# Attention: products interleaved by head, both rows of maxima copied by ScalarE, one Exp for both heads' norm, remaining sums of |w| on GpSimd

### What is the reference?

```python
scores = einsum('bihd,bjhd->bhij', Q, K) / 8 + einsum('bihd,ijd->bhij', Q, rel_k) / 8   # rel_idx = clip(j - i, -32, 32) + 32
attn = softmax(scores)
ctx = einsum('bhij,bjhd->bihd', attn, V) + einsum('bhij,ijd->bihd', attn, rel_v)
x = layernorm(x + ctx @ Wo.T + b_o)

def weight_quant(w):                      # both feed-forward weights, 4096 x 1024
    scale = 1 / clip(mean(abs(w)), 1e-5)
    return clip(round(w * scale), -1, 1) / scale
h = silu(depthwise_conv1d(act_quant(x) @ weight_quant(w1).T))
x = layernorm(x + act_quant(h) @ weight_quant(w2).T)
```

### What does the change do?

TensorE's order in a step was S2 of both heads, both 512-column halves of P1, then the products with V of both heads. It is now, for each head in turn, S2, one half of P1, and the product with V; the products for the relative positions, the maxima and the sum of |w| come after both. ScalarE copies both rows of maxima, and VectorE's copy and its semaphore go. ScalarE writes Ln of both heads into one 128-row tile and takes one Exp over it; VectorE normalises both heads ahead of its maximum of that step. The 28 sums of |w| of VectorE become three GpSimd instructions for each tile, accumulated elementwise into `wacc`, in pieces 0 to 6, with one reduction by VectorE in piece 8; GpSimd issues its transfers and adds its band between them.

```diff
+        self.wab = at("wab", 1024, F32)
+        self.wacc = at("wacc", 1024, F32)
 ...
     def p2_free(self, e, k):
         if k >= 2:
             e.wait_ge(self.sem["p2_act"], k - 1)
-        if k - 2 in self.m_slots:
-            e.wait_ge(self.sem["m_dve"], self.m_slots[k - 2] + 1)
 ...
-    def pe_p1(self, e, g):
+    def pe_p1(self, e, g, h):
 ...
-        if g >= 2:
+        if g >= 2 and h == 0:
             e.wait_ge(s["mx"], g - 1)
 ...
-        x.then_inc(s["p1"], 1)
+        if h == 1:
+            x.then_inc(s["p1"], 1)
 ...
         for g in range(NG + 3):
-            if g < NG:
-                self.pe_s2(e, g, 0)
-                self.pe_s2(e, g, 1)
+            for hp in range(2):
+                if g < NG:
+                    self.pe_s2(e, g, hp)
                 if g + LEAD < NG:
-                    self.pe_p1(e, g + LEAD)
-                if self.f_at(g):
-                    self.pe_f(e, g // 16 + 3, g % 16 - 9)
-                if self.m_at(g):
-                    self.pe_m(e, g // 16 + 1)
-                if self.w_at(g):
-                    self.pe_wsum(e)
-            for a in self.av_items(g):
-                self.pe_av(e, a)
+                    self.pe_p1(e, g + LEAD, hp)
+                for a in self.av_items(g):
+                    self.pe_av(e, a, hp)
+            if self.f_at(g):
+                self.pe_f(e, g // 16 + 3, g % 16 - 9)
+            if self.m_at(g):
+                self.pe_m(e, g // 16 + 1)
+            if self.w_at(g):
+                self.pe_wsum(e)
 ...
     def act_m(self, e, m):
         s, k = self.sem, self.k_m[m]
         e.wait_ge(s["p2"], k + 1)
+        q = self.qmt(m, 0)
+        e.activation(self.qm[64:66, q:q + 512], self.p2(k)[64:66, :], AF.Copy)
         q = self.qmt(m, 1)
         e.activation(self.qm[0:2, q:q + 512], self.p2(k)[0:2, :], AF.Copy).then_inc(s["p2_act"], 1)
 ...
-        if n:
-            e.wait_ge(s["nrm"], 2 * n - 1 + hp)
-        e.activation(self.lnt[c, :], self.av(hp)[c, :], AF.Ln).then_inc(s["ln"], 1)
-        e.wait_ge(s["ln"], 2 * n + hp + 1)
-        e.activation(self.rc[d, :], self.lnt[c, :], AF.Exp, scale=-1.0).then_inc(s["rc"], 1)
+        e.activation(self.lnt[d, :], self.av(hp)[c, :], AF.Ln).then_inc(s["ln"], 1)
+        if hp:
+            e.wait_ge(s["ln"], 2 * n + 2)
+            if n:
+                e.wait_ge(s["nrm"], 2 * n)
+            e.activation(self.rc[:, :], self.lnt[:, :], AF.Exp, scale=-1.0).then_inc(s["rc"], 1)
 ...
         for g in range(NG):
             n, i = g // 16, g % 16
-            if i == 14 and n + 1 < NP:
-                self.dve_mrow(e, n + 1)
+            if i == 4 and n:
+                self.dve_normalise(e, n - 1, 0)
+                self.dve_normalise(e, n - 1, 1)
             if g + LEAD < NG:
                 self.dve_max(e, g + LEAD)
 ...
-            if i == 4 and n:
-                self.dve_normalise(e, n - 1, 0)
-                self.dve_normalise(e, n - 1, 1)
-            if i % 4 == 2 and w < 64 and n >= 1:
-                self.dve_abs(e, w)
-                w += 1
             if g == 16 * W_PB + 6:
                 e.wait_ge(s["w_abs"], 64)
-                e.reduce_sum(self.sw[:, 6:8], self.wsum[:, :].rearrange("p (a c) -> p a c", c=32),
-                             axis=AX).then_inc(s["w_sc"], 1)
+                e.reduce_sum(self.wsum[:, ABS_PROJ:ABS_PROJ + 1], self.wacc[:, :], axis=AX).then_inc(s["w_red"], 1)
+                e.wait_ge(s["w_red"], 1)
+                e.reduce_sum(self.sw[:, 6:7], self.wsum[:, 0:32], axis=AX)
+                e.reduce_sum(self.sw[:, 7:8], self.wsum[:, 32:ABS_PROJ + 1], axis=AX).then_inc(s["w_sc"], 1)
 ...
+            for j in range(4):
+                if w < 64:
+                    self.gp_abs(e, w)
+                    w += 1
+                if j == 2 and n + 3 < NP and n < W_PB:
+                    self.gp_rel_out(e, n + 3)
+                if j == 2 and n + 1 < NP and n < W_PB:
+                    self.gp_eband(e, n + 1)
 ...
+    def gp_abs(self, e, i):
+        s = self.sem
+        x = i - ABS_PROJ
+        w = self.wst[:, i % 2 * 1024: i % 2 * 1024 + 1024]
+        o = self.wab if x else self.wacc
+        e.wait_ge(s["w_in%d" % (i % 2)], 16 * (i // 2 + 1))
+        if x:
+            e.wait_ge(s["w_abs"], i)
+        e.tensor_scalar(o[:, :], w, 0.0, 2.0, ALU.max, ALU.mult).then_inc(s["w_pos"], 1)
+        e.wait_ge(s["w_pos"], 2 * x if x else 1)
+        if x == 0:
+            e.tensor_sub(o[:, :], o[:, :], w).then_inc(s["w_abs"], 1)
+            return
+        e.tensor_sub(o[:, :], o[:, :], w).then_inc(s["w_pos"], 1)
+        e.wait_ge(s["w_pos"], 2 * x + 1)
+        e.tensor_add(self.wacc[:, :], self.wacc[:, :], o[:, :]).then_inc(s["w_abs"], 1)
 ...
-            if i % 4 == 1 and i0 < 64 and n >= 1:
+            if i % 4 == 1 and i0 < 64:
                 self.sp_wload(e, i0, 0)
                 i0 += 1
```

More of the change, by code:

```diff
@@ L562, in pe_p1 @@
         tt = 4 * b + t
-        if j == 0:
+        if j == 0 and h == 0:
             e.wait_ge(s["kb_in%d" % (m % 3)], 32 * (m // 3 + 1))
             e.wait_ge(s["c_skew%d" % (m % 2)], 32 * (m // 2 + 1))
-        if g >= 2:
+        if g >= 2 and h == 0:
             e.wait_ge(s["mx"], g - 1)
@@ L570, in pe_p1 @@
         q = self.qmt(m, hp) + t * 128
[L571 to L581, removed]
-        x.then_inc(s["p1"], 1)
+        c0 = cc * 1024 + h * 512
+        lo_c, hi_c = max(lo, c0), min(hi, c0 + 512)
+        o = self.pss[g % 2]
+        x = e.matmul(o[:, h * 512:h * 512 + 512], self.qm[:, q:q + 128],
+                     self.kb[:, self.kbt(m, hp) + c0:self.kbt(m, hp) + c0 + 512],
+                     start=True, stop=lo_c >= hi_c)
+        if lo_c < hi_c:
+            cb = m % 2 * CBW + 96 + (hp * 4 + t) * CB + lo_c - (128 * tt - 32)
+            x = e.matmul(o[:, lo_c - cc * 1024:hi_c - cc * 1024], self.ident[:, :],
+                         self.cbuf[:, cb:cb + hi_c - lo_c], start=False, stop=True)
+        if h == 1:
+            x.then_inc(s["p1"], 1)
     def pe_s2(self, e, g, hp):
@@ L590, in pe_s2 @@
         if i == 0 and hp == 0:
-            e.wait_ge(s["m_dve"], n + 1)
             e.wait_ge(s["p2_act"], self.k_m[n] + 1)
@@ L602, in pe_s2, with pe_av @@
         x.then_inc(s["p2"], 1)
-    def pe_av(self, e, a):
+    def pe_av(self, e, a, hp):
         s, n, i = self.sem, a // 16, a % 16
@@ L608, in pe_av @@
         u = self.order(b)[i]
[L609 to L612, removed]
-                e.wait_ge(s["nrm"], 2 * n - 1 + hp)
[L614 to L620, removed]
+        if i == 0 and hp == 0:
+            e.wait_ge(s["vb_in%d" % (n % 2)], 64 * (n // 2 + 1))
+        if i == 0 and n:
+            e.wait_ge(s["nrm"], 2 * n - 1 + hp)
+        e.wait_ge(s["p2_act"], self.k_s[a, hp] + 1)
+        pt = (2 * a + hp) % NPT * 512
+        for j, (t0, t1, slot) in enumerate(self.av_parts(b, u)):
+            vt = (n % 2 * 22 + slot) * WIN + hp * 64
+            x = e.matmul(self.av(hp)[:, t0 * 128:t1 * 128], self.vb[:, vt:vt + 128],
+                         self.pt[:, pt + t0 * 128:pt + t1 * 128], start=(i == 0 and j == 0), stop=False)
+        x.then_inc(s["av"], 1)
     def pe_u(self, e, n):
@@ L643, in pe_attention @@
                 self.pe_f(e, m, q)
[L644 to L648, removed]
+        for g in range(LEAD):
+            self.pe_p1(e, g, 0)
+            self.pe_p1(e, g, 1)
+            if g == 15:
+                self.pe_m(e, 0)
         for g in range(NG + 3):
-            if g < NG:
-                self.pe_s2(e, g, 0)
-                self.pe_s2(e, g, 1)
+            for hp in range(2):
+                if g < NG:
+                    self.pe_s2(e, g, hp)
                 if g + LEAD < NG:
-                    self.pe_p1(e, g + LEAD)
-                if self.f_at(g):
-                    self.pe_f(e, g // 16 + 3, g % 16 - 9)
-                if self.m_at(g):
-                    self.pe_m(e, g // 16 + 1)
-                if self.w_at(g):
-                    self.pe_wsum(e)
-            for a in self.av_items(g):
-                self.pe_av(e, a)
+                    self.pe_p1(e, g + LEAD, hp)
[7 more added lines that the diff above has]
+                self.pe_wsum(e)
             if g >= 16 and g % 16 == 2:
@@ L788, in dve_m @@
         e.tensor_sub(bass.AP(self.mcol, 1, [[512, 128], [64, 8]]), self.nm[:, :], hi).then_inc(s["mm"], 1)
[L790 to L794, removed]
     def dve_normalise(self, e, n, hp):
@@ L798, in dve_normalise @@
         d = slice(64 * hp, 64 * hp + 64)
-        e.wait_ge(s["rc"], 2 * n + hp + 1)
+        e.wait_ge(s["rc"], n + 1)
         q0 = (n % 8) * S + (n // 8) * 512
         e.tensor_mul(self.qt[d, q0:q0 + 512], self.av(hp)[d, :], self.rc[d, :]).then_inc(s["nrm"], 1)
[L803 to L807, removed]
     def dve_attention(self, e):
@@ L815, in dve_attention @@
         self.dve_m(e, 0)
-        self.dve_mrow(e, 0)
         for g in range(16, LEAD):
             self.dve_max(e, g)
-        w = ABS_PROJ
```

(15 more changed lines are left out.)

### Where does the old version spend its time?

The page is one execution under the profiler, slowest core; times in us unless marked ns, Lnnn a source line. Parts: engine busy times, 40 slices in busy tenths (PEclk is TensorE's granted clock), DMA queues, the critical chain, the costliest instruction groups (busy, mean ns, idle before and its releaser), DMA issues.

```text
span 2311.2 us, 30938 instructions; the slowest of 8 cores (2291.4 to 2311.2 us)
## 1 busy us (share of the span) xinstructions
PE 1692.9 (73%) x8304; PEld 760.0 (33%) x8450; DVE 1546.5 (67%) x2016; ACT 984.6 (43%) x1653; POOL 495.4 (21%) x495
## 2 busy tenths in 40 slices
PE   4399338678778888888888878653758867967856
PEld 2144103233333434444443433221323323423322
DVE  6034338677777777777777774587577778678772
ACT  0012216556567777777777766100332222312300
POOL 2000011111114655555555551221000000000000
PEclk9699759788789999999999998876878989978967
DMA  9848963556558778787878874644100102103121
GB/s 160 174 134 208 255 153 93 131 138 127 131 127 180 160 160 176 180 165 168 167 172 183 165 153 80 198 137 133 54 1 19 37 19 101 37 10 110 32 106 55
DMA packets 263500, 287.91 MB, mean 125 GB/s; under 512 B 168297, under 2 KB 213354, under 8 KB 262826
## 3 DMA queue, kind: packets, MB, share of 16 engines
q1 hardware_dynamic: 233258, 239.78, 41.4%
q0 software_dynamic: 30080, 46.15, 10.9%
HBM read 200.59 MB, written 76.09 MB: 120 GB/s over the span
## 4 chain that ended last, share of the span: by engine, by line
PE 46%; DVE 22%; issue 12%; DMA 8%; SPq 6%; ACT 6%; DVEq 1%; ACTq 0%; POOL 0%; POOLq 0%
PE pss L595 9%; PE pss L575 7%; PE pss L1187 6%; DMA wst<-w_in 5%; PE pss L1204 5%; PE psm L618 4%; PE psc L618 4%; DVE mxc L761 4%; PE pss L426 3%; DVE acc L1328 2%; ACT pt L693 2%; SPq L294 2%; PE psc L1204 2%; DVE h L1306 2%; PE pss L600 1%
## 5 line engine op out<-in xcount | busy, mean ns | idle before, releaser
L693 ACT ACTIVATE pt<-pss 128x512 bf16<-128x512 f32 x1024 | 563.6, 595 | 276.9 <-PE pss L595 163.0
L761 DVE TENSOR_REDUCE mxc<-pss 128x1 f32<-128x1024 f32 x512 | 618.4, 1217 | 68.7 <-PE pss L575 65.5
L595 PE MATMUL pss<-qm,kb 128*128 128x512 bf16 x976 | 364.1, 397 | 138.3 <-ACT pt L693 76.5
L575 PE MATMUL pss<-kb,qm 128*128 128x512 bf16 x988 | 330.7, 404 | 25.1 <-DVE mxc L761 23.2
L1187 PE MATMUL pss<-xqt,w1q 128*128 128x512 bf16 x995 | 257.4, 417 | 104.7 <-DVE h L1306 102.3
L1254 ACT ACTIVATE h<-pss,cb,cw 128x512 f32<-128x512 f32 x128 | 98.7, 777 | 418.8 <-PE pss L1187 360.1
L1204 PE MATMUL pss<-w2s,xq 128*128 128x512 fp8e4 x768 | 219.0, 396 | 21.6 <-DVE y L1376 13.0
L760 DVE COPY sraw<-pss 128x192 f32<-128x192 f32 (+1 forms) x288 | 95.2, 331 | 198.7 <-PE pss L580 101.4
L595 PEld LDWEIGHTS pss<-qm,kb 128*128 128x128 bf16 x1024 | 100.7, 100 | 343.6 <-issue 302.0
L618 PE MATMUL psm<-pt,vb 128*128 128x512 bf16 (+3 forms) x694 | 207.7, 346 | 5.5 <-DVE qt L801 4.5
L618 PE MATMUL psc<-pt,vb 128*128 128x512 bf16 (+2 forms) x687 | 206.2, 348 | 4.5 <-DVE qt L801 2.9
(11 more groups left out here) (159 smaller groups left out, 2209.7 us busy)
## 6 DMA issues: line engine op xcount, KB each, us to landing
wst<-w_in SPq DMA_DIRECT2D x128, 512.0 KB, 6.0
kb<-k_d SPq DMA_DIRECT2D x64, 256.0 KB, 4.1
w2s<-w2q_d SPq DMA_DIRECT2D x32, 512.0 KB, 3.6
f_d<-fbuf POOLq DMA_DIRECT2D x64, 192.0 KB, 4.2
cbuf<-f_d POOLq DMA_DIRECT2D x64, 192.0 KB, 3.8
u_d<-pw SPq DMA_DIRECT2D x64, 192.0 KB, 5.1
xr<-x_in SPq DMA_DIRECT2D x16, 512.0 KB, 3.7
x_d<-xr SPq DMA_DIRECT2D x16, 512.0 KB, 2.6
```

The lines of the kernel that those rows point to most:

```text
L575: x = e.matmul(o[:, h * 512:h * 512 + 512], self.qm[:, q:q + 128], self.kb[:, self.kbt(m, hp) + c0:self.kbt(m, hp) + c0 + 512], start=True ...
L595: x = e.matmul(o, self.kb[:, kt:kt + 128], self.qm[:, q:q + 512], start=True, stop=not near)
L693: e.activation(self.pt[:, x % NPT * 512:x % NPT * 512 + 512], self.p2(k), AF.Exp).then_inc(s["p2_act"], 1)
L761: e.reduce_max(self.mxc[:, c:c + 1], self.pss[g % 2][:, :], axis=AX).then_inc(s["mx"], 1)
```

### How fast was the old version?

| what | value |
|---|---|
| median of 3 runs | 2316.89 us (2314.83 to 2319.97) |
| the profiled execution's span, slowest core | 2311.2 us |
| spans of the 8 cores | 2291.4 to 2311.2 us |
| TensorE busy | 1692.9 us (73%) |
| VectorE busy | 1546.5 us (67%) |
| ScalarE busy | 984.6 us (43%) |
| GpSimd busy | 495.4 us (21%) |
| mean granted TensorE clock, die 0 and die 1 | 0.883 and 0.878 |

### Faster or slower?

Change in run time: -2.3%.

The changed kernel takes 2265.11 us (median of 4 runs, 2261.53 to 2270.17) against 2318.43 us before; the ratio is 0.9774 with a 95% interval of 0.9753 to 0.9796, about 52 us less.

A forecast was written before the change was run, and what follows sets the result against it. The prediction took TensorE's stream to set attention's pace, held up by VectorE and ScalarE. Its terms, 40 + 22 + 15 = 77 us with interleaving at nothing, gave 2240 us, between 2195 and 2282 in 8 cases of 10.

The forecast's parts named there:

- The sums of |w|: Early attention pieces: taking VectorE's 28 sums away saves at most 63 us, counted as 40 for the lower clock.
- the price of the work on GpSimd: Early attention pieces: GpSimd's three instructions over 1024 columns take an estimated 5 us a tile, 20 us a piece of about 35.
- transfers have some steps of slack: Early attention pieces: GpSimd's transfers can be issued some steps later; no time was counted for them.
- The rival that the prediction named: Pieces 1 to 7: GpSimd delivers bands late and TensorE waits; with its other half, 2335 us; slower at all had chance 0.07.
- Its other half: Each piece: P1's halves further apart and VectorE's early wait for the norm cost 1.5 us; part of the 2335 us case.
- The row of maxima: Every attention piece: copying on ScalarE gains 0.7 of TensorE's 1.4 us wait, 22 us over 32 pieces.
- One Exp less: ScalarE's queue in attention, where TensorE waits for an exponential: one Exp fewer gives back 0.6 us, some 15 us in all.
- Interleaving TensorE's work by heads: Attention steps: spreads ScalarE's and VectorE's work, but no wait is clearly removed, so counted as nothing.

### Why the time fell by 52 us and not by 77

The main cause of the measured gain is ScalarE's norm: one Exp over both heads, in place of one for each. With only the norm put back the kernel loses 20 us (ratio 0.9862 against 0.9774), and the late pieces of attention (the last 22 of 31 intervals from one piece to the next) go from 676.5 to 701.3 us; with the norm kept, TensorE's order and the row's copy being as before, they take 684.1 us, where the kernel before takes 716.8, and the whole kernel keeps its gain (ratio 0.9762). The parts of the change overlap, so that their gains do not add up: without the norm 32 of the 52 us are still there. The gain that was meant to be largest, taking the sums of |w| off VectorE, added nothing to the other parts, because GpSimd, with a chain of 41 us a piece, became the limit of the same early pieces. The forecast of 77 us had four terms.

- **The sums of |w|, forecast at 40 us: the step that failed.** VectorE's cost was read rightly. It was bounded at 63 us for 28 tiles; with GpSimd's work per tile cut to its first instruction the 8 early intervals with the sums take 246.9 us, and with the sums back on VectorE 309.1, so 62 us were to be had. The 63 was cut to 40 for the lower clock of these pieces, 0.82 to 0.84, and that was not a limit of its own: with GpSimd relieved, the granted clock is 0.98. What failed is the next step, the price of the work on GpSimd, "an estimated 5 us or so a tile, 20 us a piece of about 35". It rests on a two-input addition of 768 columns, 1464 ns, which scaled by columns gives 5.9 us for three instructions, and one of the three is of another kind. The rows of the changed kernel, 340 to 700 us:

```profile
L910 POOL TENSOR_SCALAR wab<-wst 128x1024 f32<-128x1024 f32 x27 | 98.0, 3628 | 2.7 <-POOL wacc L917 2.4 <-POOL wacc L913 0.2
L917 POOL TENSOR_TENSOR wacc<-wacc,wab 128x1024 f32<-128x1024 f32 x27 | 63.4, 2349 | 3.9
L915 POOL TENSOR_TENSOR wab<-wab,wst 128x1024 f32<-128x1024 f32 x27 | 63.3, 2345 | 4.0
```

 With the gaps a tile takes 8.7 us, four of them 35 us, and with the band (2.9 us) and the two pairs of transfers (1.6 us each) 41 us. Five of the early intervals of the changed kernel are 40.5 to 41.0 us each: GpSimd's chain is the period. The next step, that GpSimd's "transfers have some steps of slack", failed with it. The issues of the bands' transfers, 440 to 700 us, before and after (in the last part the idle time in front of them):

```profile
L905 POOL DMA_DIRECT2D cbuf<-f_d x12 | 9.1, 760 | 112.4 <-PE pss L600 112.0 <-issue 0.4
```

```profile
L897 POOL DMA_DIRECT2D cbuf<-f_d x14 | 10.9, 779 | 11.6 <-PE pss L599 11.6
```

 Before, GpSimd stood ready for 112.4 us until TensorE let it issue them; now that is 11.6 us, and most are issued when the queue comes to them. The timeline of the changed kernel shows one such delay:

```profile
441.51 2.35 POOL L917 TENSOR_TENSOR wacc<-wacc,wab 128x1024 f32<-128x1024 f32 x1
...
443.80 1.57 POOL L897 DMA_DIRECT2D cbuf<-f_d  x2
...
453.50 0.59 PE L574 MATMUL pss<-kb,qm 128*128 128x512 bf16 x1 [8.61 <-DMA cbuf<-f_d]
```

 TensorE idles 8.6 us and comes back at half speed (0.59 us in place of 0.38 for the same product). The rival that the prediction named had bands delivered late, and this half of it is what happened: 57.4 us of waiting over the span. Its other half, a cost of the interleaving and of VectorE's earlier norm, did not come: each put back alone gains nothing (0.9793 and 0.9770). The late bands did not turn the result round since VectorE's sums had cost the same pieces as much: with them back on VectorE the ratio is 0.9772, with them on GpSimd 0.9774. What the move would do without the rest of the change was not measured. It may be more than nothing: with the norm back and the sums on GpSimd the early intervals take 308.7 us, and 325.1 before the change.
- **The row of maxima, copied by ScalarE in place of VectorE, forecast at 22 us.** TensorE's wait for it did shrink, from 40.0 to 13.0 us over nearly all of attention, but with the copy back on VectorE in the changed kernel the late pieces lose only 2.4 us, and the ratio goes to 0.9809, whose interval (0.9761 to 0.9856) also contains the 0.9774 of no loss. What failed is counting a wait as time: a late piece in which the clock did not fall is 0.4 us shorter by the move, not 0.7. The late pieces spend 13.6 us at half clock with the copy on VectorE, and 21.0 to 38.4 us in the kernels with both copies on ScalarE and one Exp; why is open. With TensorE's order put back as well, the late pieces lose 7.6 us (684.1) but the kernel none (0.9762).
- **One Exp less, forecast at 15 us: too small.** It measured 25 us in the 22 late pieces when the norm was put back, and 33 us when it was the only change there. The step counted the instruction's 0.6 us alone. With the norm put back, a late piece without a fall of the clock is 0.7 us longer, 15 us over 22, as the step said. The other 9 us lie mostly in pieces with a fall, and over all 22 TensorE's busy time for the same products is 597.3 us in place of 587.5.

  In the old order of TensorE's work a piece without a fall is 1.3 us shorter by the norm (30.7 in place of 32.0), 29 us over 22, and the first of TensorE's two waits at the end of a piece shrinks from 1.50 to 0.78 us. Why it is twice the instruction's length there is open. The clock's part in these 33 us is small, though the time at half clock falls from 45.9 to 13.6 us. In the kernel before a piece with a fall takes 0.8 us more than one without (32.8 and 32.0); in the changed kernel with the sums back on VectorE it takes 1.3 us more (31.3 and 30.0). That last kernel spent 38.4 us at half clock in its late pieces, the changed one 21.0, and yet they took the same time (675.4 and 676.5 us): the changed kernel waited 9.7 us there for the transfer of a tile (`ut`), the other not at all.

  That the gain is the Exp, and not VectorE normalising earlier, rests on putting VectorE's order back alone in the changed kernel: the ratio shows no loss (0.9770), and a piece without a fall takes 30.1 us, not 30.9. In the old order of TensorE's work the two were not parted.

- **Interleaving TensorE's work by heads, forecast at nothing: right.** With the old order put back alone the late pieces take 677.5 us in place of 676.5, and the ratio is 0.9793 (0.9756 to 0.9830).

The sum of 77 us was thus made of a term of 40 that came to about 2, one of 22 that came to a few, and one of 15 that came to 25 or more. That the time, 2265 us, fell inside the range (2195 to 2282) is in part luck, since these errors cancelled.

### What carries over to other kernels?

Before work goes to an idle engine that also issues transfers, price its instructions by rows of the same operation and form, and add up its whole cycle, transfers included, against the period; an engine that was busy for 21% of the span became the limit of a quarter of attention afterwards. Where one cost is taken away and the time stays, cut the new owner's work in one run, even at the price of the output: here that showed 60 us that neither version had. A wait of TensorE can cost more than its length where the clock falls behind it, here 0.8 to 1.3 us for each piece with a fall. But kernels with the same late instructions spent 21 to 38 us at half clock, so that this is no gain to forecast. Where parts of a change overlap, take each out by itself and also keep each by itself: the norm taken out cost 20 us, and kept by itself beside the sums it gave the whole gain.

### What did the runs show of the hardware?

- GpSimd took 3.63 us for a one-input instruction of 128 x 1024 f32 (maximum with 0, times 2, into another tile), 3624 to 3639 ns in 27 cases. In the kernel before, the instructions that make the ternary weights on the same engine, also 128 x 1024, took 1.12 us (multiply, add, in place), 1.04 us (minimum, maximum, in place) and 1.04 us (add, multiply, into another tile, bf16). What makes the difference was not tried. The Trainium skill, page "GPSIMD Engine Reference", section 4.1, puts two-input elementwise work there at about twice VectorE's time and one-input work at roughly line rate. The first agrees with 2.35 us here beside VectorE's 1.22 us for a two-input multiplication over as many columns, one input in PSUM. For the second the three short ones come near, beside 0.81 us for a one-input instruction of VectorE over as many columns (subtract, multiply, in place); the 3.63 us differ, and there the measurement decides.
- After two waits of 1.50 and 0.93 us with a few products between them, TensorE's granted clock fell to 0.50 for 3.4 us. The same stretch of the program had such a fall in some pieces of one run and not in others: in the kernel before in every second late piece, with the sums back on VectorE in about half of them. The piece behind the one shown, in the kernel before, had the same two waits (2.4 us together, the longer one 1.5 us) and kept 1.00.
- ScalarE's Exp took 627 ns over 64 rows and 629 ns over 128 rows of 512 columns, so that the second head's 64 rows cost no time.
